# Two attention and mixture layers on one core: where rows are normalised, how the query bias is added, and when transfers are issued

**Profile.** The page is one execution under the profiler, slowest core; times in us unless marked ns, Lnnn a source line. Parts: engine busy times, 40 slices in busy tenths (PEclk is TensorE's granted clock), DMA queues, the critical chain, the costliest instruction groups (busy, mean ns, idle before and its releaser), DMA issues.

```text
span 335.5 us, 7726 instructions
## 1 busy us (share of the span) xinstructions
PE 263.2 (78%) x2153; PEld 198.1 (59%) x2169; DVE 231.8 (69%) x945; ACT 181.2 (54%) x515; POOL 146.5 (44%) x176
## 2 busy tenths in 40 slices
PE   6567899699778989798999777888888468999500
PEld 2435566455558788687989555565655234899500
DVE  7878798678876677577777759999887721234324
ACT  2476767465456746556788465777655220745100
POOL 7260005523463712426870067555555772154600
PEclk9879999989999999999999999999999959999955
DMA  8332466757984555926555326544454114111157
GB/s 197 84 73 78 126 181 187 215 149 199 274 255 140 172 174 152 189 67 157 156 145 142 105 70 212 135 130 140 139 154 144 52 53 110 52 39 42 32 156 235
DMA packets 66906, 46.24 MB, mean 138 GB/s; under 512 B 8624, under 2 KB 62256, under 8 KB 66864
## 3 DMA queue, kind: packets, MB, share of 16 engines
q1 hardware_dynamic: 62048, 37.37, 40.3%
q0 software_dynamic: 3680, 7.71, 8.0%
q10 hardware_dynamic: 1136, 0.66, 0.9%
HBM read 22.01 MB, written 15.84 MB: 113 GB/s over the span
## 4 chain that ended last, share of the span: by engine, by line
PE 42%; DVE 23%; DMA 10%; issue 10%; SPq 4%; ACT 4%; POOL 3%; DVEq 1%; ACTq 1%; POOLq 0%
PE ps L836 7%; PE ps L827 6%; DVE mx L1032 6%; PE ps L904 4%; PE ps L913 4%; DMA qst<-ql 4%; SPq L434 3%; DMA w<-ys 2%; PE ps L618 2%; PE ps L690 2%; PE ps L698 2%; PE ps L817 2%; PE ps L637 2%; PE ps L675 1%; DMA xb<-xs 1%
## 5 line engine op out<-in xcount | busy, mean ns | idle before, releaser
L1901 POOL DMA_INDIRECT xs<-xl,slot x32 | 31.6, 987 | 43.6 <-DVE slot L1203 35.7
L1937 POOL DMA_INDIRECT hT<-ys,yrow x32 | 34.9, 1091 | 34.2 <-issue 27.0
L1032 DVE TENSOR_REDUCE mx<-ps 128x8 bf16<-128x512 f32 x64 | 43.1, 684 | 9.3 <-PE ps L637 9.0
L1829 ACT ACTIVATE oT<-ps,b 128x128 f32<-128x128 f32 x124 | 38.8, 365 | 15.5 <-PE ps L827 13.2
L1738 ACT ACTIVATE pT<-ps 128x512 f32<-128x512 f32 x64 | 37.7, 592 | 15.0 <-PE ps L676 14.1
L836 PE MATMUL ps<-w,oT 128*128 x248 | 40.9, 287 | 1.4 <-ACT oT L1829 0.6
L827 PE MATMUL ps<-xbT,w1b 128*128 128x128 f32 x248 | 38.4, 277 | 1.0 <-DVE yb L1533 0.7
L1926 POOL DMA_INDIRECT xs<-xl,slot x32 | 32.0, 1002 | 13.4 <-issue 7.9
L836 PEld LDWEIGHTS ps<-w,oT 128*128 128x128 f32 x248 | 32.5, 191 | 6.2 <-issue 5.7
L827 PEld LDWEIGHTS ps<-xbT,w1b 128*128 128x128 f32 x248 | 32.8, 192 | 2.4 <-ACT xbT L1673 1.6
L1673 ACT ACTIVATE xbT<-ps 128x128 f32<-128x128 f32 (+1 forms) x70 | 20.1, 288 | 22.8 <-PE ps L817 11.3
(11 more groups left out here) (241 smaller groups left out, 616.7 us busy)
## 6 DMA issues: line engine op xcount, KB each, us to landing
w<-in_L_ffn_W SPq DMA_DIRECT2D x24, 256.0 KB
xb<-xs SPq DMA_DIRECT2D x62, 64.0 KB, 2.9
ys<-yb SPq DMA_DIRECT2D x14, 256.0 KB, 2.8
qst<-qh SPq DMA_DIRECT2D x45, 64.0 KB, 2.6
xs<-hT SPq DMA_DIRECT2D x4, 512.0 KB, 4.4
w<-in_L_ffn_W SPq DMA_DIRECT2D x16, 128.0 KB
ys<-hT SPq DMA_DIRECT2D x4, 512.0 KB, 3.6
w<-ys SPq DMA_DIRECT2D x8, 256.0 KB, 7.1
```

The source lines that it names most:

```text
L1032: dve.tensor_reduce(m.mx[:, n % 2, u // 2, 8 * (u % 2):8 * (u % 2) + 8], PA[u % 2][:].rearrange("p (h k) -> p h k", h=8), AX.X, ALU.max).t ...
L1829: i = fn(m.h0[:, J % 2, g * P:(g + 1) * P], [PT_[0], PT_[1], PO][J % 3][:, g * P:(g + 1) * P], ACT.Relu, bias=m.b1_0[:, bass.ds(e, 1), g])
L1901: pool.indirect_dma_start(xs0[b // SPLIT], bass.IndirectOffsetOnAxis(ap=m.slot[:, 2 * b + t, k:k + 1], axis=0), m.xl[:, b % XLB, 0, t, 0:D ...
L1937: pool.indirect_dma_start(m.yl[:, b % 4, k, t, :], None, ys0[b // SPLIT], bass.IndirectOffsetOnAxis(ap=m.yrow[:, 2 * b + t, k:k + 1], axis=0),
```

**Starting point.**

| | before |
|---|---|
| time, median of 3 runs | 338.3 us (338.09 to 339.64) |
| profiled execution: time, span | 337.33 us, 335.5 us |
| busy: PE, DVE, ACT, POOL | 78%, 69%, 54%, 44% |
| DVE busy in 205 to 225 us (layer 1's attention) | 19.18 of 20 us |
| DVE busy in 225 to 245 us | 18.41 of 20 us |
| granted clock over the span | 0.944 |

**Task.**

```python
x = x + L0_xattn(layernorm(x), ctx)                 # q = x @ Wq, softmax, @ Wp + bp
x = x + L0_ffn(layernorm(x))                        # 16 experts, top 2
x = x + L1_xattn(layernorm(x), ctx, ctx, mask1, mask2)
x = x + L1_ffn(layernorm(x))                        # 8 experts, top 2, capacity 256

# L1_xattn
q = (query @ Wq.T + bq); k = (key @ Wk.T + bk); v = (value @ Wv.T + bv)
att = q k / sqrt(d); masked entries get -1e9; prob = softmax(att); out = prob @ v
```

**Change tried.**

- Layer 1's outgoing rows are computed by ScalarE as `x * rs + less`, with `less = -mean * rs` from VectorE (`row_shift`); they stand ahead of the copy `sums` in ScalarE's order. `rank_sums` and `slots` move ahead of `newton`.
- Layer 1's query bias is added in the projection's bank by three matmuls with one row each (the bias in three bfloat16 parts against `live`), and the normalisation's scale and shift are multiplied with a live column (`rl`), in place of `bias_query`.
- The two first clears are issued before the loop of layer 0, the expert weights go one pair per iteration but for one, and the pad fills go into the block loop.
- In the last iterations of layer 1 VectorE takes the batch that is further behind first, TensorE puts two transposed score groups of the last batch forward, and the warm-up before the experts has 26 matmuls for 36.

```diff
+            clear(0, 0)          # before the loop of layer 0
+            clear(0, 1)
             def later(L, i):
                 if i == 1:
-                    clear(0, 0)
-                    clear(0, 1)
...
             def weight_pairs(L, i):
-                for b in ((), (), (0, 1), (2,), (3,), (4, 5), (6,), (7,))[i]:
+                for b in ((), (0,), (1,), (2,), (3,), (4, 5), (6,), (7,))[i]:
                     ffn_weights(L, b)
-                    fill(L, b)
...
+                if J == 16:
+                    sp.wait_ge(sem.in_place, 16 * 4)
+                if 16 <= J < 16 + E1N:
+                    fill(J - 16)
...
             def q_product(L, b):
-                mm(PJ[:, 0:S], wq[L][:], m.xnT[:, n % 2, :]).then_inc(sem.q_ps, 1)
+                i = mm(PJ[:, 0:S], wq[L][:], m.xnT[:, n % 2, :], start=True, stop=(L == 0), skip_group_check=True)
+                if L == 1:
+                    for part in range(3):
+                        i = mm(PJ[:, 0:S], m.bqs[:, part, :], m.live[0:1, b, :], start=False, stop=(part == 2), skip_group_check=True)
+                i.then_inc(sem.q_ps, 1)
...
# TensorE, order(1): ranks ahead of the warm rows
-                        (scores, 1, 2), (scores_T, 0, 2), (warm_rows, None), (scores_T, 0, 3), (scores, 1, 3), (ranks, -2),
+                        (scores, 1, 2), (scores_T, 0, 2), (ranks, -2), (warm_rows, None), (scores_T, 0, 3), (scores, 1, 3),
...
-            steps(1, order(1), first=0)
+            steps(1, order(1), first=0, end=B - 2)
+            steps(1, order(1)[:-3], first=B - 2, end=B - 1)
+            scores_T(1, B - 1, 0)
+            scores_T(1, B - 1, 1)
+            xl_transpose(1, B - 3)
+            o_transpose(1, B - 2)
+            router(1, B - 3)
+            steps(1, order(1)[4:5] + order(1)[7:], first=B - 1, end=B)
+            steps(1, order(1), first=B)
             last_counts()
-            warm_up(PA[0], 36)
+            warm_up(PA[0], 26)
...
-            def bias_query(b):
-                stt(m.qf[:, n % 2, :], PJ[:, 0:S], m.bq[:, 0:1], m.live[:, b, :], ALU.add, ALU.mult).then_inc(sem.qf_ok, 1)
...
+            def row_shift(b):
+                p = b % 2
+                stt(m.less[:, p, :], m.mv[:, 1, p, :, 0], -1.0, m.rs[:, 1, p, :], ALU.mult, ALU.mult).then_inc(sem.less_ok, 1)
...
+            def live_scale(b):
+                p = b % 2
+                at["scale"] = mark(tt(m.rl[:, p, :], m.rs[:, 0, p, :], m.lc[:, b, :], ALU.mult))
...
# VectorE, second_iteration: the second half of its order
+                if on(done_):
+                    own_ranks(1, done_)
                 if on(scored):
                     maximum(1, scored, 3)
                 if on(done_):
-                    own_ranks(1, done_)
+                    rank_sums(1, done_)
+                if on(done_):
+                    slots(1, done_)
                 if i <= B:
                     newton(1, i)
+                if on(fresh):
+                    live_scale(fresh)
                 if on(then_fresh) and not late:
                     add_scaled(then_fresh, 0)
                 if on(add):
-                    rows_out(1, add)
-                if on(done_):
-                    rank_sums(1, done_)
+                    row_shift(add)
                 if on(then_fresh) and not late:
                     add_scaled(then_fresh, 1)
-                if on(done_):
-                    slots(1, done_)
...
# ScalarE
-                            (guess, None), (weights, 0, 3), (early_rows, 4, 1), (maxima, 1), (sums, 0), (shares, -2), (xlT, -1), (normal, 3)]
+                            (guess, None), (weights, 0, 3), (early_rows, 4, 1), (maxima, 1), (rows, -1), (sums, 0), (shares, -2), (xlT, -1), (normal, 3)]
...
+            def rows(L, b):
+                act.wait_ge(sem.less_ok, b + 1)
...
+                act.wait_ge(sem.xl_ps, n - 1)
+                for t in range(QT):
+                    i = fn(m.xl[:, b % XLB, 0, t, 0:D], m.x[:, 2 * b + t, :], ACT.Identity, scale=m.rs[:, 1, p, t:t + 1],
+                           bias=m.less[:, p, t:t + 1])
+                i.then_inc(sem.xl_ok, 1)
```

More of the change, by code:

```diff
@@ L87, in tensors @@
     m.bp = sb("bp", [P, P])
-    m.bq = sb("bq", [P, 1])
+    m.bqf = sb("bqf", [1, P])
+    m.bqs = sb("bqs", [1, 3, P], BF16)
+    m.lc = sb("lc", [P, B, QT])
+    m.rl = sb("rl", [P, 2, QT])
     m.bk = sb("bk", [P, 1])
@@ L125, in tensors @@
     m.shift = sb("shift", [P, 2, QT])
+    m.less = sb("less", [P, 2, QT])
     m.xn = sb("xn", [P, 2, QT, D])
     m.xnT = sb("xnT", [P, 2, S])
-    m.qf = sb("qf", [P, 2, S])
     m.qr = sb("qr", [P, 2, S])
@@ L245, in mixture_kernel @@
         sem.q_ps = ctx.enter_context(nc.semaphore("q_ps"))
-        sem.qf_ok = ctx.enter_context(nc.semaphore("qf_ok"))
+        sem.bq_ok = ctx.enter_context(nc.semaphore("bq_ok"))
+        sem.lc_ps = ctx.enter_context(nc.semaphore("lc_ps"))
+        sem.lc_ok = ctx.enter_context(nc.semaphore("lc_ok"))
         sem.qh_ok = ctx.enter_context(nc.semaphore("qh_ok"))
@@ L264, in mixture_kernel @@
         sem.x1_ok = ctx.enter_context(nc.semaphore("x1_ok"))
+        sem.less_ok = ctx.enter_context(nc.semaphore("less_ok"))
         sem.xl_ok = ctx.enter_context(nc.semaphore("xl_ok"))
@@ L388, in ffn_weights, with fill @@
                     sp.dma_start(dst, src).then_inc(sem.in_ffn, 16)
-            def fill(L, b):
-                if b == 0:
-                    sp.wait_ge(sem.in_place, 16 * 4)
+            def fill(b):
                 sp.dma_start(xs1[b * REG1 + UP1 - CAP:b * REG1 + UP1, :].rearrange("(p r) d -> p (r d)", r=2),
@@ L449, in later @@
                 if i == 2:
-                    for dst, src in ((m.bv[:], a["L1_xattn_bv"].partition_broadcast(P)), (m.bq[:], a["L1_xattn_bq"]),
+                    for dst, src in ((m.bv[:], a["L1_xattn_bv"].partition_broadcast(P)), (m.bqf[:], a["L1_xattn_bq"]),
                                      (wq[1][:], a["L1_xattn_Wq"])):
@@ L592, in live_keys, with live_columns @@
                 mm(bank[name][:], m.onesb[0:S2, :], m.keep[:, 2 * g:2 * g + 2, :]).then_inc(sem.live_ps, 1)
+            def live_columns():
+                after_read("PM")
+                read["PM"] = (sem.lc_ok, 1)
+                for t in range(NT):
+                    i = mm(PM[:, t:t + 1], m.keep[:, t // QT, t % QT * P:(t % QT + 1) * P], m.onesb[0:S2, 0:1])
+                i.then_inc(sem.lc_ps, 1)
             def block_rows(h):
@@ L616, in q_product @@
                 after_read("PJ")
-                read["PJ"] = (sem.qf_ok, b + 1) if L else (sem.qr_ok, n + 1)
-                mm(PJ[:, 0:S], wq[L][:], m.xnT[:, n % 2, :]).then_inc(sem.q_ps, 1)
+                read["PJ"] = (sem.qr_ok, n + 1)
+                if n == B:
+                    pe.wait_ge(sem.bq_ok, 1)
+                i = mm(PJ[:, 0:S], wq[L][:], m.xnT[:, n % 2, :], start=True, stop=(L == 0), skip_group_check=True)
[3 more added lines that the diff above has]
+                i.then_inc(sem.q_ps, 1)
             def scores(L, b, u):
@@ L877, in _ @@
                     block_rows(1)
+                if s == 34:
+                    live_columns()
                 if s in (48, 54):
@@ L998, in live_queries, with live_columns, query_bias @@
                    ALU.min).then_inc(sem.live_ok, 1)
+            def live_columns():
+                dve.wait_ge(sem.lc_ps, 1)
+                ts(m.lc[:], PM[:, 0:NT].rearrange("p (b t) -> p b t", b=B), 1.0, None, ALU.min).then_inc(sem.lc_ok, 1)
+                dve.wait_ge(sem.lc_ok, 1)
+            def query_bias():
+                bh, bm, bl = (m.bqs[:, part, :] for part in range(3))
+                then(copy(bh, m.bqf[:]))
+                then(tt(m.bqf[:], m.bqf[:], bh, ALU.subtract))
+                then(copy(bm, m.bqf[:]))
+                then(tt(m.bqf[:], m.bqf[:], bm, ALU.subtract))
+                copy(bl, m.bqf[:]).then_inc(sem.bq_ok, 1)
             def mask_rows(g):
@@ L1166, in running @@
                     tt(m.s2[:, b % 3, :, 0:E], m.s1[:, n % 2, :, 0:E], m.oh[:, 2 * b + 1, :, 0:E], ALU.add).then_inc(sem.oh_ok, 1)
-            def bias_query(b):
-                n = B + b
-                dve.wait_ge(sem.q_ps, n + 1)
-                dve.wait_ge(sem.live_ok, 4)
-                stt(m.qf[:, n % 2, :], PJ[:, 0:S], m.bq[:, 0:1], m.live[:, b, :], ALU.add, ALU.mult).then_inc(sem.qf_ok, 1)
             def rest_query(L, b):
@@ L1176, in rest_query @@
                 dve.wait_ge(sem.qh_ok, n + 1)
-                tt(m.qr[:, n % 2, :], m.qf[:, n % 2, :] if L else PJ[:, 0:S], m.qh[:, n % 2, :], ALU.subtract).then_inc(sem.qr_ok, 1)
+                tt(m.qr[:, n % 2, :], PJ[:, 0:S], m.qh[:, n % 2, :], ALU.subtract).then_inc(sem.qr_ok, 1)
             def low_query(L, b):
@@ L1235, in rows_out @@
                 if b >= XLB:
-                    dve.wait_ge(sent[L][b % XLB], scattered(b, b % XLB))
-                elif L == 1:
-                    dve.wait_ge(sent[0][b], scattered(B, b))
```

(54 more changed lines are left out.)

**Predicted.** It took query transfers to bound layer 0's attention and VectorE, busy over nine tenths, layer 1's iterations. Layer 0, layer 1 and drain summed to 338.3 - 2.5 + 0 + 0 = 335.8 us, 8 in 10 between 331.5 and 340.0.

**After the run.** The kernel became slower by 3.3%. Here and in the experiments a ratio goes by the fast executions alone, while a time is the median of all.

A forecast was written before the change was run, and what follows sets the result against it.

The forecast's parts named there:

- VectorE loses about 0.8 us of work per iteration, and the later transposes eat it: Layer 1's iterations: about 0.8 us less VectorE work, offset by VectorE's next transposes coming 0.6 to 1.0 us later.
- the term for layer 1: Layer 1 as a whole: between -2 and +2 us, taken as 0.
- Layer 0 gives 2.5 us by evenly spread transfers.: Layer 0's attention, waiting for query transfers: spread issues make two iterations take about 2 x 9.41 us, 2.5 us less.
- The drain gives half a microsecond, which the shorter warm-up may give back.: Drain: earlier slots and reordered tails save half a microsecond, which the shorter warm-up may cost again; net 0.
- The warm-up term: Warm-up before layer 1's experts: cutting it may give back the drain's half microsecond.
- The other side: Layer 1's eight iterations each wait 0.6 us more for ScalarE's rows, layer 0 gives only 1 us: about 342 us; slower 0.17.

**Why the prediction was wrong: the layer's chain was seen, but its price was taken as nothing.**

**The main cause.** The prediction was 335.8 us; the kernel took 350.15 us. Each iteration of layer 1's attention is a ring: TensorE's list up to the last scores, VectorE's last maximum and Newton step, the normalised rows, the copy of the attention output, TensorE's transposes. The change put four things on it: three bias products (0.43 us), the ranks (0.2 us), rank sums and slots (0.3 us), and 0.88 us of rows on ScalarE ahead of the copy, in place of 0.60 us on VectorE that ran beside it. A middle iteration went from 9.12 to 10.39 us: 0.42 us of that lies in TensorE's list up to the last scores, 0.85 us from VectorE's last maximum to the next transposes. With all four undone the iterations were back at 9.0 us, and the kernel took 343.06 us, 1.5% above the kernel before where the change had made it 3.3%: about half of the loss. The shorter warm-up and the moved transfers, measured alone, are enough to cover the rest (below).

**"VectorE loses about 0.8 us of work per iteration, and the later transposes eat it", taken as 0 for the layer.** This is the step that failed: the term for layer 1, put at 0 within 2 us either way, measured 4.3 us over the six intervals between transposes. The mechanism was named (the copy starts behind the rows, the transposes come 0.6 to 1.0 us later), and the trace has it: the copy started at 232.91 us right behind rows that ran from 232.01. Wrong was to set the relieved work of VectorE against it. In the kernel before TensorE's last scores ended at 226.70 us and VectorE took their maximum at 226.74 us, so that less work on VectorE ahead of that point could bring next to nothing: TensorE's list stood there with the same length. After the change VectorE waited 1.09 us for the transposes in the iteration read. And the sum left out what was added to TensorE's list: the bias products and the ranks. With the rows back on VectorE alone the kernel still took 345.77 us, its TensorE list running 7.15 us without a wait in an iteration of 9.80 us. The last of the intervals, in the drain, cost another 2.2 us.

**The parts don't add up one by one.** The rows on ScalarE alone, in the kernel before, cost 0.7% (342.13 us against 339.17 us), and in its trace five of six iterations were together only 0.5 us longer. Putting the rows alone back on VectorE in the changed kernel gave the most of any single part: 345.77 us, 1.8% above the kernel before, with iterations of 9.5 to 9.8 us. Undoing the bias alone gave nothing (349.56 us), and undoing the ranks' place alone left the iterations at 10.0 to 10.6 us (348.55 us). A likely reason is that two lists are about equally long, so that taking from one leaves the other; only the four together brought 9.0 us back. By their times alone the kernel without the four parts and the one without the rows can't be told apart (1.5% and 1.8%, with intervals of about one percentage point either way).

**"Layer 0 gives 2.5 us by evenly spread transfers."** The stalls seemed to go as forecast: two iterations took 19.69 us for 21.83 us. But these stalls differ between executions: from the third to the fifth transposes of the attention output the kernel before took 21.7 us, and with nothing changed but a shorter warm-up it took 19.8 us, as the changed kernel did. And in the changed kernel these iterations came 1.9 us later, with the two clears moving their data at 26 to 30 us and a granted clock of 0.73 and 0.50 there, where it was 1.00 before. With the transfers alone the kernel before showed the same (0.88 and 0.50, first transposes at 35.4 us for 33.1 us). The clears don't do it by themselves: of the seven traces that have them ahead of the loop, four have the half clock there and their first transposes at 34.9 to 35.7 us, the three others at 33.6 to 34.0 us. The blocks started at 102.11 us for 102.15 us: 0 of 2.5 us. Over all traces they started at 101.1 to 102.3 us with the new transfers and at 102.1 to 103.9 us with the old. And the eight pad fills, which the prediction put at nothing in the block loop, cost time there: with the transfers alone SyncE issued the key transfers 3.9 us later, a block waited 1.98 us for its rows, TensorE then ran 3.4 us at half the clock, and the stretch to layer 1's second batch took 100.5 us for 97.0 us. In the three traces with the old transfers this stretch takes 96.6 to 97.3 us, in the seven with the new ones 99.3 to 102.6 us. The time of that kernel, 338.51 us against 337.85 us with an interval from 0 to 1%, agrees with a net loss up to 3.4 us and rules a gain of 2.5 us out.

**"The drain gives half a microsecond, which the shorter warm-up may give back."** The drain lost time where a gain was forecast: the step from the seventh to the eighth transposes took 8.46 us for 6.23 us. The ranks, put ahead of the last batch's scores, held them 2.3 us, and the clock fell to half before the last values; with the ranks back in place the step took 7.07 us. The warm-up term was too small. The ten warm-up matmuls left out let TensorE wait 3.24 us and run from 293.2 to 300.0 us, the first expert and part of the second, at half the clock: 11.60 us to the fourth expert's rows for 9.28 us with 36 in the same kernel. By the times the ten matmuls are worth 1.8% in the kernel before (341.78 us with 26 against 336.09 us with 36) and nothing clear of the noise in the changed one (348.64 us with 36). The two kernels with either warm-up have 9.3 us after waits of 0.49 and 0.79 us, and 11.0 and 11.6 us after waits of 2.60 and 3.24 us. By the Trainium skill (TensorE: Matmul & The Clock Gate, Part 1) half rate is the default state and activity releases it, with which these traces agree.

**The other side.** The way to slower that the prediction gave was this one (the rows of ScalarE hold up every iteration), with 342 us and a chance of 0.17 for slower. It priced one of the four parts, and no warm-up.

**What stays open.** The kernel with the four parts undone is 1.5% above the one before. The moved transfers alone cost the kernel before 0.5% (interval 0 to 1%) and the shorter warm-up alone 1.8% (1.3 to 2.3%), which is enough to cover it, but no run undid all of them together. The reordered tails of the drain and the live column (0.16 us on VectorE in each iteration) were never undone by themselves. From the eighth transposes to the first expert's rows the changed kernel took 1.6 us more than before; with the four parts undone it was 0.4 us more, and which of them it was isn't known.

**What to carry to other kernels.**

Price a change of engines on the ring of an iteration: follow the chain from one instruction to the same one an iteration later, and add what goes onto it and comes off it, on every engine; an engine's busy share doesn't show it: here VectorE's fell from 69% to 66% while the time rose. The Trainium skill (Perfetto Trace Analysis, Optimizing Scalar/DVE Operations) has moving work from a saturated VectorE to ScalarE as something that may make sense; here VectorE was busy 19.18 of 20 us, and moving the rows alone brought no gain but 0.7% more time: the row work landed in front of a copy that the next engine waits for. In an in-order list, what waits for another engine goes behind what is ready, in the drain above all. Judge a warm-up by the wait that is left behind it.

**What the runs showed of the hardware.**

- Three bfloat16 products with a single contraction row and 256 columns hold TensorE for 0.43 us at full clock, against 0.49 us for the 128-row float32 product before them.
- A pair of 128x128 float32 activations with scale and bias per row took 0.88 us on ScalarE, the same normalisation by VectorE 0.60 us.
- The ten warm-up matmuls delayed the first expert's rows by 0.2 us at most (22.42 us behind the eighth transposes with 26 and 22.59 us with 36 in the changed kernel, 20.83 and 20.86 us in the one before, where the warm-up ran under GpSimd's last scatters and the reading back of the rows), and shortened the way from the first to the fourth expert's rows by 2.3 and 1.7 us.
- Eight small fills of 0.44 to 1.28 us each on SyncE's queue put off the key transfers behind them by 3.9 us and the results behind those by 2.7 us, and so held a block that has nothing to do with them.
- TensorE's clock went to half behind single waits in the middle of the program: behind the wait for queries in layer 1 (242.6 to 246.0 us, with the rows on ScalarE in the kernel before) and behind the wait of 1.98 us for a block's rows (147.0 to 150.4 us, with the transfers alone).
